# Experts' part of a transformer layer: projection, LayerNorm and transposes of the second next chunk set half an expert to an expert sooner, and seven waits per chunk left out

## What was changed

In TensorE's order both halves of the projection stand behind expert 2's first product (before: one behind expert 2's, one behind expert 3's), and the transposes stand behind expert 6's second product (before: expert 7's). VectorE does each LayerNorm stage one m sooner, and makes the low halves of the transposed rows at m = 14 in place of 16. ScalarE copies the transposed rows out ahead of expert 6. GpSimd takes the square roots ahead of expert 4, and adds input and bias after expert 0. The first products of experts 1 to 7 no longer wait for `xnT_ready`.

```diff
--- before.py
+++ after.py
@@ -1726,8 +1726,8 @@
         nc.scalar.activation(exps[:], shifted[:], ACT.Exp).then_inc(exps_ready, 1)
 
     def first_product(pe, n, u, e):
-        pe.wait_ge(xnT_ready, done(n))
-
+        if e == 0:
+            pe.wait_ge(xnT_ready, done(n))
         pe.wait_ge(hid32_ready, n * E + e - 1 + LEAD * E)
         for k in range(KD):
             for i, (a, z) in enumerate(PRODUCTS):
@@ -1808,7 +1808,7 @@
         def body(i, u, chunk, n, ahead):
             for e in range(E):
                 second_product(n, e)
-                if e == E - 1 and ahead >= 2:
+                if e == E - 2 and ahead >= 2:
                     turned(pe, n + 2, u, bank[:, 4:6, :])
                 if ahead >= 1:
                     first_product(pe, n + 1, 1 - u, e)
@@ -1819,9 +1819,9 @@
                     routed(pe, n + 1, 1 - u, bank[:, 2, :])
                 if e == 2 and ahead >= 1:
                     scored_back(pe, n + 1, bank[:, 2, :])
-                if e in (2, 3) and ahead >= 2:
-
-                    projected(pe, n + 2, u, e - 2, bank[:, 4 + e - 2, :])
+                if e == 2 and ahead >= 2:
+                    for half_of in range(2):
+                        projected(pe, n + 2, u, half_of, bank[:, 4 + half_of, :])
             last_bias(n)
 
         over_chunks(pe, at, body)
@@ -1901,13 +1901,12 @@
 
         def body(i, u, chunk, n, ahead):
             for e in range(E):
-                if e == 5 and ahead >= 2:
+                if e == 4 and ahead >= 2:
                     roots(pool, n + 2)
                 if ahead >= 1:
                     low(n + 1, e)
                 if e == 0 and ahead >= 2:
                     att_lows(pool, n + 2, u)
-                if e == 2 and ahead >= 2:
                     x_and_bias(pool, n + 2, i + 1, u)
 
         over_chunks(pool, at, body)
@@ -1948,7 +1947,7 @@
                 gate(dve, at, 0, stage, bank[:, 2, :])
 
         gate_at = (4, 5, 6, 7, 8, 9, 10, 12, 13, 14, 15, 16, 17)
-        norm_at = (7, 8, 9, 10, 11, 12)
+        norm_at = (6, 7, 8, 9, 10, 11)
 
         def body(i, u, chunk, n, ahead):
             dve.wait_ge(gates_ready, n + 1)
@@ -1958,7 +1957,7 @@
                     gate(dve, n + 1, 1 - u, gate_at.index(m), bank[:, 2, :])
                 if ahead >= 2 and m in norm_at:
                     norm(dve, n + 2, u, norm_at.index(m))
-                if ahead >= 2 and m == 16:
+                if ahead >= 2 and m == 14:
                     lows(n + 2, u)
 
         over_chunks(dve, at, body)
```

## What the kernel has to compute

```python
x = x + attention(layernorm(x))     # x (4, 2048, 256), 16 heads of 16, rotary q and k, causal; out @ Wo.T + bo
x = x + experts(layernorm(x))
# experts(x), 8 experts of width 128:
x_norm = x / maximum(norm(x), 1e-12); c_norm = centroids / maximum(norm(centroids), 1e-12)
logits = einsum('bsd,ed->bse', x_norm, c_norm) + einsum('bsd,ed->bse', x, w_route)
gates  = softmax(where(logits >= second_highest(logits), logits, -inf))
h      = gelu(einsum('bsd,edh->bseh', x, w1) + b1)
out    = einsum('bse,bsed->bsd', gates, einsum('bseh,ehd->bsed', h, w2) + b2)
```

## The kernel as it stood

| what | before |
|---|---|
| time, median of 3 (lowest to highest) | 1647.04 us (1646.71 to 1648.3) |
| the profiled execution, its span | 1648.82 us, 1646.7 us |
| PE busy, 1580 to 1600 us | 19.59 of 20 us |
| DVE busy, same stretch | 17.71 of 20 us |
| ACT busy, same stretch | 10.65 of 20 us |
| POOL busy, same stretch | 12.05 of 20 us |
| granted TensorE clock, same stretch | 1.00 of full |

### Its profile

How to read it: one execution, slowest core, us unless ns; L and a number is a source line. 1 busy time by engine, 2 the same in 40 slices (tenths; PEclk the granted TensorE clock), 3 DMA queues, 4 the chain that set the end, 5 groups by cost and what they waited for, 6 DMA issues and landing times. The chain is left out here.

```text
span 1646.7 us, 32040 instructions
## 1 busy us (share of the span) xinstructions
PE 1586.3 (96%) x11815; PEld 856.9 (52%) x11815; DVE 760.5 (46%) x1787; ACT 1308.2 (79%) x1541; POOL 796.3 (48%) x644
## 2 busy tenths in 40 slices
PE   6799999999999999999999999999999999999998
PEld 5633433334343343433333333333588888888887
DVE  6632333333343333433311113133388788787887
ACT  4589999898999989999899999999756555465563
POOL 2743644445454454545443433435455555655552
PEclk9899999999999999999999999999999999999999
DMA  5997765727557374573738626710111212112100
GB/s 169 326 204 173 122 122 141 118 100 136 111 124 119 125 138 102 109 136 120 135 84 161 87 52 116 111 38 8 59 40 38 76 38 68 47 38 76 38 23 30
DMA packets 82476, 167.17 MB, mean 102 GB/s; under 512 B 10572, under 2 KB 39412, under 8 KB 74676
## 3 DMA queue, kind: packets, MB, share of 16 engines
q1 hardware_dynamic: 82356, 165.57, 44.9%
HBM read 98.41 MB, written 67.11 MB: 101 GB/s over the span
## 5 line engine op out<-in xcount | busy, mean ns | idle before, releaser
L922 ACT ACTIVATE b_probs<-bank 128x1024 f32<-128x1024 f32 x1088 | 1009.0, 1132 | 82.3 <-PE bank L755 80.7
L1002 POOL TENSOR_TENSOR b_probs<-b_probs,b_tri 128x512 f32<-128x512 f32 (+1 forms) x320 | 337.9, 1070 | 560.3 <-ACT b_probs L922 560.2
L777 PE MATMUL bank<-b_probs,b_v 128*32 128x512 f32 (+3 forms) x5120 | 582.7, 541 | 13.2 <-POOL b_probs L1002 9.5
L755 PE MATMUL bank<-b_q,b_k 48*128 48x512 f32 (+3 forms) x2560 | 436.2, 420 | 13.1 <-DMA b_v<-v_dram 8.6
L755 PEld LDWEIGHTS bank<-b_q,b_k 48*128 48x128 f32 x2560 | 204.8, 185 | 406.6 <-ACT b_probs L922 246.8
L1888 POOL TENSOR_TENSOR c_hid<-c_hid,c_hid 128x512 fp32r<-128x512 f32 x128 | 165.5, 1293 | 184.1 <-ACT c_hid L1852 183.4
L1849 ACT ACTIVATE c_hid<-bank,c_b 128x512 f32<-128x512 f32 x128 | 88.3, 690 | 187.7 <-PE bank L1734 184.9
L1930 DVE SCALAR_TENSOR_TENSOR c_acc<-bank,c_gates,c_acc 128x256 f32<-128x256 f32 x448 | 191.8, 475 | 68.4 <-PE bank L1767 68.0
L777 PEld LDWEIGHTS bank<-b_probs,b_v 128*32 128x32 f32 x5120 | 110.8, 108 | 201.3 <-issue 149.2
L1244 DVE STREAM_TRANSPOSE b_o<-bank 128x512 f32<-128x512 f32 x64 | 45.9, 717 | 364.1 <-PE bank L777 364.1
L1767 PE MATMUL bank<-c_w,c_hid 128*128 128x256 f32 x1536 | 208.6, 285 | 0.0
(11 more groups left out here) (138 smaller groups left out, 1148.5 us busy)
## 6 DMA issues: line engine op xcount, KB each, us to landing
parts_dram<-a_parts SPq DMA_DIRECT2D x64, 512.0 KB, 8.3
b_q<-parts_dram SPq DMA_DIRECT2D x90, 256.0 KB, 8.9
b_k<-parts_dram SPq DMA_DIRECT2D x90, 256.0 KB, 18.7
v_dram<-a_v SPq DMA_DIRECT2D x16, 1024.0 KB, 5.2
b_v<-v_dram SPq DMA_DIRECT2D x15, 1024.0 KB, 24.5
a_x<-x SPq DMA_DIRECT2D x16, 512.0 KB, 4.0
att_dram<-b_on SPq DMA_DIRECT2D x256, 32.0 KB, 1.7
c_att_sb<-att_dram SPq DMA_DIRECT2D x16, 512.0 KB, 4.5
```

What stands on the lines that cost most here:

```text
L755: mm = pe.matmul(scores_slot(m)[:, side, part.columns], k_sb[g % 2][of, pair, part.keys], q_sb[g % 2][of, pair, part.tokens], start=True, ...
L777: mm = pe.matmul(bank[2 * HD * j:2 * HD * (j + 1), 6 + half[chunk], part.queries], v_heads[g % 2][:, part.kb, j, :], probs[(2 * n + j // 2 ...
L922: nc.scalar.activation(probs[m % PB][:], scores_slot(m), ACT.Exp, scale=1.0 / HD).then_inc(probs_ready, 1)
L1002: nc.gpsimd.tensor_tensor(of, of, tri_sb[:].unsqueeze(2).to_broadcast([P, 2, len(steps[n].masked), P]), ALU.mult).then_inc(probs_masked, 1)
```

## Timing with the edit

Run time went up by 3.2%.

| what | before | after |
|---|---|---|
| time, median | 1647.5 us (1646.71 to 1648.3) | 1699.16 us (1696.59 to 1700.28) |
| span of the profiled execution | 1646.7 us | 1697.3 us |
| ratio after to before, 95% interval | | 1.0316 (1.0303 to 1.033) |
| mean granted TensorE clock over the span | 0.994 | 0.983 |

What follows compares the result with a forecast made beforehand. TensorE was taken as busy nearly without a gap in the experts' part; per chunk 3.0 less 0.4, less 0.33, plus 0.3, less 0.1 gave about 2.5 us, 35 us over 14 chunks: 1682 us, between 1662 and 1694 us.

Steps and rivals of the forecast that it cites:

- The wait for the normalised rows: Experts' part: TensorE's transposes wait for VectorE's last normalised rows about 3.0 us a chunk, where the old wait was 0.4 us.
- The low halves: Experts' part, TensorE's first product: making them at m = 14 ends its wait for them, gaining 0.33 us a chunk.
- the seven waits: TensorE's waits left out per chunk, for a semaphore long passed: priced at nothing to 0.3 us, entered as 0.1 us.
- The output banks: Experts' part: VectorE's additions come later, so banks come free later; 0.3 us a chunk added, an estimate.
- TensorE's own work: Experts' part: the sum held changes in waits only, about 2.5 us a chunk, with no term for slower matmuls.
- The other side: Experts' part: VectorE's chain ends by 1504.9, both waits go, 10.3 us; kernel about 1636 us; chance 0.07 of over 0.2% faster.

## Looking back

### Why the prediction was right in direction and too small

**The main cause.** The kernel took 1699.2 us after 1647.5 because TensorE stood idle 3.0 us in each of 14 chunks (41.9 us in all, 5.7 before): the transposes of chunk n + 2 were set an expert sooner, and VectorE's LayerNorm did not have its rows ready. Two things make that wait. One is the transposes' earlier place: put back in the changed kernel, it left 1675.6 us. The other is that GpSimd's subtractions of experts 4 and 5 now run beside the last normalising on VectorE and lengthen it: with GpSimd kept away from it the changed kernel took 1669.6 us. With both undone it took 1647.7 us, the time of before. In the changed kernel the collision is thus the larger of the two, 28 to 30 us against 22 to 24. Of the 51.7 us, 37.1 are idle time and 13.4 are matmuls slowed by a low clock after the waits. The transposes' group moved alone, with all the rest as before and no collision, made 1701.6 us, since the rows then come as late as they did before and the wait is 3.26 us.

**The wait for the normalised rows: right in size by luck.** The step was: the LayerNorm stages stand one m sooner, but the chain of VectorE starts later by half a projection, so the rows come at the old place while TensorE wants them an expert sooner, 3.0 us. Measured 3.0 us, and with the collision away 1.57 us. The chain was taken over with the lengths of before, and these changed. The second half of the normalising (L1622) took 2.16 us in place of 0.72. The logits' stage (L1687), 1.53 us before beside GpSimd's addition of input and bias (L1567), took 0.63 us, and smaller stages together some 0.4 us less. So 1.4 us more and 1.3 us less nearly cancelled: the chain was forecast at 12.0 us and measured 12.1, and without the collision it is 10.65. That the logits' stage is shorter because the addition stands sooner is read from the order and not tested by itself; where only the transposes were moved, the addition stayed beside it and it took 1.55 us. The cause of the long normalising is the order on GpSimd: its square roots now stand ahead of expert 4's subtraction and wait for the variance, so that the subtractions of experts 4 and 5 run back to back, 2.53 us, just when the last rows are normalised. With GpSimd made to wait until the rows are done, the normalising took its 0.7 us, the wait fell from 41.9 to 21.9 us and the kernel took 1669.6 us. The Trainium skill, "SBUF — State Buffer", section "Who interferes with whom", says that GpSimd shares a pair of memory ports with VectorE, that a tensor_scalar in a mode that uses both of VectorE's ports needs that pair, and that whoever comes second is blocked until the other's instruction ends. The trace agrees: the two normalising instructions took 0.89 and 1.35 us and each ended 0.16 us after one of GpSimd's two subtractions, the last at 1543.86 after 1543.70. Which mode they run in, no run here shows.

**The low halves and the seven waits: right.** Low halves made at m = 14 were to end their wait. The wait for the low halves, 4.6 us, went to zero. The seven waits, priced at nothing to 0.3 us a chunk and entered with 0.1, are worth nothing: left out alone, 1647.05 us against 1646.9.

**The output banks: right.** The second products were to wait 0.3 us a chunk more for output banks, an estimate; measured 5.5 us over 14 chunks, 0.4 us.

**The step that failed: TensorE's own work was taken as unchanged.** The sum had idle time only, 2.5 us a chunk or 35 us; the idle time grew by 37.1 us. The missing 13.4 us are matmul busy time, 1.0 us a chunk in the mean. After the 3.0 us without a matmul the granted clock fell in 11 of the 14 chunks: in one of them it was 0.59 and then 0.56 of full speed over 3.95 us, the transposes took 1.78 us in place of 1.09, and the six matmuls of the first product after them 2.66 us in place of 1.64. With matmuls whose result is overwritten put into the wait, the clock stayed at 1.00 and the kernel was 9.2 us faster, at 1690.0 us, although it did more. The Trainium skill, "TensorE: Matmul & The Clock Gate", section "What's actually happening", says that a gate lets half of the clock pulses through when the array has been idle and all of them when it is active; the stretches of the trace at 0.59 and 0.56 and those at 1.00 agree with it. Why the clock stayed full after 3 of the 14 equal waits stays open.

**The other side.** The way named for a faster kernel was that VectorE's chain ends by the time TensorE wants the rows. It missed by 3 us, by 1.6 us with the collision gone, and even with the transposes back at their place and the collision gone, the projection and LayerNorm as changed left 9.2 us of the 10.3 us of waits.

### What to carry to other kernels

Before a consumer is set earlier, follow the producer's chain to its first wait: here the same change that took one addition and one gate stage (1.5 us) out of the chain put 1.5 us of projection ahead of its start. Price an idle stretch of about 3 us on TensorE at its length and a third more (here 3.0 us brought 1.0 us of slow matmuls in the mean of 14 chunks, 1.8 us brought 0.6 us, and 1.6 us none). When the order on GpSimd changes, look at which VectorE instructions its work now lies beside; a stage of 0.7 us on the path became 2.2 us, which cost more than the early transposes did.

### What the runs showed of the hardware

- Equal idle stretches of TensorE were not followed by equal clocks. After 3.0 us without a matmul (changed kernel) the granted clock fell in 11 of 14 chunks, in one of them to 0.59 and 0.56 over 3.95 us, and after 3.26 us (transposes moved alone) in 11 of 14. After 1.8 us (transposes put back) it fell in 5 of 14, once to 0.82 and 0.52, and after 1.57 us (GpSimd kept away from the normalising) in none. What decides was not tested.
- A normalising instruction on VectorE of 128 x 256 elements takes 0.41 us, and up to 1.35 us beside GpSimd's subtraction of 128 x 512. VectorE's additions from PSUM kept their 475 ns in both kernels.
- With the clock kept full, bank waits rose from 5.5 to 11.6 us, both where work was added and where the wait was shortened. So the slow matmuls had partly hidden other waits.
